# Raw scores of an attention unit written to memory in two halves instead of one transfer

## The chip, the cores and the metric

The kernel runs on one core of a Trainium2 chip. The metric is the device time of one execution in microseconds (us), as the median of several runs. Matrix products run on TensorE (PE), elementwise work on VectorE (DVE), ScalarE (ACT) and GpSimd (POOL); SyncE (SP) issues nearly all DMA transfers, in one queue that 16 DMA engines serve together.

## What is computed

The input x is 8 x 512 x 128 (batch, sequence, width), there are 16 heads of width 8, and everything is float32. Cut to what matters here, for each batch and head:

```python
AC = einsum('bihd,bjhd->bhij', q + u, k)           # content scores
BD = relative_shift(einsum('bihd,jhd->bhij', q + v, p))   # position scores, shifted
attn = softmax((AC + BD) / sqrt(d))
out = x + (attn @ val) @ Wf + bf                   # then a feed-forward layer with
                                                   # ternary weights, exact GELU, LayerNorm
def relative_shift(emb):                           # one zero column ahead of each row,
    padded = concatenate([zeros(b, h, l1, 1), emb], axis=-1)   # then reread with another pitch
    return padded.reshape(b, h, l2 + 1, l1)[:, :, 1:, :].reshape(b, h, l1, l2)
```

The relative shift is what the change touches. A 512 x 512 matrix of raw position scores gets a column of zeros, is laid out as rows of 513 numbers, and is reread, from number 512 on, as rows of 512.

## The kernel before, in words

A **unit** is one head of one batch, 128 in all. Its 512 x 512 scores are four tiles of 128 x 512. The program of each engine walks over bodies (one for each batch, and two more that drain the pipeline; those of batches 2 to 6 are a hardware loop), and in a body over 16 steps k, one for each head. The work of several units overlaps by lags written out by hand (`LAG_SCORE` 3, `LAG_EXP` 4, `LAG_PV` 5, `LAG_OUT` 7 steps, line 32).

The path of a unit n, handled at step k of body b:

- Step k, PE: `raw_scores` (L1101) makes the four raw tiles in the PSUM banks `act_ps` from `q_rows` and `pos_rows`. Two of the four are made ahead of `attend` (L1147, the product of probabilities and values of an older unit), two behind it.
- Step k, ACT: `raw_copy` (L609) copies each tile into `raw[:, k % 2, tile, 1:513]`, whose column 0 holds zeros. Each copy adds one to `raw_copied`. Ahead of the first copy ACT waits until the raw scores of unit n-2 are written, as they lie in the same half of `raw` (L607). `in_middle` can put other ACT work between the second and the third copy.
- Step k, SP: waits for all four copies (L407) and for the last reading of the ring's slot (L409), and writes 128 partitions x 4 tiles x 513 numbers, 8208 bytes in a row for each partition, to the DRAM buffer `raw_dram[k % 4]` (L410). The transfer adds 16 to `raw_written[slot]`.
- Step k+1, SP: waits for this to be written (L416) and reads it back with the pitch of 512 into `score` (L419), 1 MB again. Here the relative shift happens.
- Step k+3: PE makes the content scores (L1113), DVE adds them to `score` with a row maximum (L801) and subtracts the maximum (L811). Step k+4: PE transposes (L1129) and ACT takes the exponential (L617). Later steps multiply with the values and move the heads' output.

SP works its list in order. In a step it holds: the write of unit n (L410), the read of unit n-1 (L419), at even steps the two loads of `q_rows` for step k+2 (L366, in `load_q`), two loads of `k_rows` (L379, in `load_k`), at two of four steps four small moves of the heads' output (L443), and at some steps loads and stores of a batch (L346, L355, L450, L461). Whatever SP waits for also holds back all that stands behind it, and transfers are worked off by the DMA engines in the order of issue.

Of the kernel before, what the change touches and what calls it, by code (L numbers as in the profile page):

```python
# [17 lines left out]
P = 128  # L18
T = S // P
FT = F // P  # L20
UNITS = B * H
ROW = S + 1
RING = 4
# [118 lines left out]
def build(nc, x, wq, bq, wk, bk, wv, bv, wpos, wf, bf, u, v, gamma, beta, w_fc, ln_w, ln_b, w_proj, pe_t, out):  # L142
    ctx = ExitStack()
    with ctx:
# [23 lines left out]
        raw = sb("raw", [P, 2, T, ROW])  # L168
# [169 lines left out]
        @block.sync  # L338
        def _(sp):
            sp.dma_start(wpos_sb[:], wpos).then_inc(pos_w_loaded, 16)  # L340
            sp.dma_start(pe_sb, pe_t).then_inc(pos_w_loaded, 16)

            def load_x(b):
                if not (isinstance(b, int) and b == 0):
                    sp.wait_ge(k_stored, b * 32)
                sp.dma_start(x_prep[:], at(x, b).rearrange("(p t) d -> p t d", p=P)).then_inc(x_loaded, 16)  # L346

            def store_split(b, kinds):

                for kind in kinds:  # L350
                    sp.wait_ge(split_lo, b * 3 + kind + 1)
                    for part in range(2):
                        row = (2 * kind + part) * HD
                        rows = at(q_dram, b)[:, row:row + HD, :] if kind < 2 else at(k_dram, b)[:, :, part, :]
                        sp.dma_start(rows, split[:, kind, part, :].bitcast(F32)  # L355
                                     ).then_inc(q_stored if kind < 2 else k_stored, 16)

            def load_q(b, k):

                slot = k // 2 % RING  # L360
                sp.wait_ge(q_stored, b * 64 + 64)
                n = b * H + k
                if not (isinstance(n, int) and n < 2 * RING):
                    sp.wait_ge(content_done, (n - 2 * RING + 2) * T)
                for i in range(2):
                    sp.dma_start(q_rows[64 * i:64 * i + 64, slot, :].bitcast(F32),  # L366
                                 at(q_dram, b)[k + i].unsqueeze(1).to_broadcast([4 * HD, 2, S])).then_inc(q_loaded[slot], 16)

            def load_k(b, k):

                slot = k % RING
                if k == 0:
                    sp.wait_ge(k_stored, b * 32 + 32)
                n = b * H + k
                if not (isinstance(n, int) and n < RING):
                    sp.wait_ge(content_done, (n - RING + 1) * T)
                for part in range(2):
                    row = 64 * (k % 2) + 2 * HD * part
                    sp.dma_start(k_rows[row:row + 2 * HD, slot, :].bitcast(F32),  # L379
                                 at(k_dram, b)[k].rearrange("d r m -> (d r) m")).then_inc(k_loaded[slot], 16)  # L380

            load_x(0)
            for dst, src in ((wq_sb, wq), (wk_sb, wk), (wv_sb, wv)):
                sp.dma_start(dst[:], src).then_inc(prep_w_loaded, 16)
            sp.dma_start(bv_all[:], bv.partition_broadcast(P)).then_inc(prep_w_loaded, 16)

            sp.wait_ge(pos_lo, 1)
            for part in range(2):
                sp.dma_start(p_dram[:, :, part, :], split[:, 0, part, :].bitcast(F32)).then_inc(pos_stored, 16)
            sp.wait_ge(pos_stored, 2 * 16)  # L390
            sp.wait_ge(zeroed_pool, 1)
            for unit_row in range(2):
                for part in range(2):
                    row = 64 * unit_row + 2 * HD * (2 + part)
                    sp.dma_start(pos_rows[row:row + 2 * HD, unit_row:H:2, :].bitcast(F32),
                                 p_dram[unit_row:H:2].rearrange("h d r m -> (d r) h m")).then_inc(pos_loaded, 16)
            store_split(0, (0, 1, 2))
            sp.wait_ge(zeroed_dve, 1)
            load_q(0, 0)

            def body(b):
                for k, o in steps(b):
                    n = unit(b, k)

                    if n is not None:
                        slot = k % RING
                        sp.wait_ge(raw_copied, n * T + T)  # L407
                        if not (isinstance(n, int) and n < RING):
                            sp.wait_ge(shifted_read[slot], (turn(b, k, 0) + 1) * 16 - 16)  # L409
                        sp.dma_start(raw_dram[slot].rearrange("(p t m) -> p t m", p=P, m=ROW),  # L410
                                     raw[:, k % 2, :, :]).then_inc(raw_written[slot], 16)

                    m = unit(b, k, 1)
                    if m is not None:
                        slot = (k - 1) % RING
                        sp.wait_ge(raw_written[slot], turn(b, k, 1) * 16 + 16)  # L416
                        if not (isinstance(m, int) and m < RING):
                            sp.wait_ge(turned, (m - (RING - 1)) * T)
                        sp.dma_start(score[:, slot, :, :],  # L419
                                     raw_dram[slot][S:S + S * S].rearrange("(p t m) -> p t m", p=P, m=S)  # L420
                                     ).then_inc(shifted_read[slot], 16)

                    if has_units(b):
                        if k % 2 == 0 and k + 2 < H:
                            load_q(b, k + 2)
                        elif k + 2 == H and has_prep(b):
                            load_q(b + 1, 0)
                        load_k(b, k)

                    for half in range(2):  # L430
                        if unit(b, k, LAG_OUT + half) is None or (k - half - LAG_OUT) % GROUP != GROUP - 1:
                            continue
                        g = turn(b, k, LAG_OUT + half, GROUP)
                        gl = ((k - half - LAG_OUT) // GROUP) % GROUPS
                        if half == 0:
                            if gl == 0 and has_post(b):

                                sp.wait_ge(aux_filled, bank_index(b, "attn_out") + 1)
                            sp.wait_ge(heads_copied, g + 1)
                        dst, moved, first = ((o_sum, sums_moved, HD), (o_t, heads_moved, 0))[half]  # L440
                        for i in range(GROUP):
                            row = (gl * GROUP + i) * HD
                            sp.dma_start(dst[row:row + HD, :], heads_out[32 * i + first:32 * i + first + HD, gl % 2, :]  # L443
                                         ).then_inc(moved[gl % 2], 16)
                    if has_prep(b) and k == 0:
                        load_x(b + 1)
                    if has_post(b) and o == 8:
                        if has_tail(b) and not draining(b):
                            sp.wait_ge(aux_free, bank_index(b, "proj") + 1)
                        sp.dma_start(x_of(b - 1)[:], at(x, b - 1).rearrange("(p t) d -> p t d", p=P)).then_inc(post_x_loaded, 16)  # L450
                    if last_tail(b) and o == 9:
                        for t in range(0, T, 2):
                            sp.wait_ge(aux_free, bank_index(b, "proj") + (t + 2))
                            sp.dma_start(out[B - 1].rearrange("(p t) d -> p t d", p=P)[:, t:t + 2, :],
                                         y_out[:, t:t + 2, :]).then_inc(y_stored, 16)
                    elif has_tail(b) and o == 9:
                        if draining(b):
                            sp.wait_ge(late_y, 1)
                        else:
                            sp.wait_ge(aux_free, bank_index(b, "proj") + 1)  # L460
                        sp.dma_start(at(out, b - 2).rearrange("(p t) d -> p t d", p=P), y_out[:]).then_inc(y_stored, 16)  # L461
                    if has_prep(b) and 11 <= k <= 13:
                        store_split(b + 1, (k - 11,))

            bodies(sp, body)
            sp.wait_ge(y_stored, 16 * (B - 1) + 2 * 16)

# [81 lines left out]
        def _(act):  # L549
# [52 lines left out]
            def raw_copy(b, k, it):  # L602
# [1 line left out]
                if n is None:  # L604
                    return
                if it == 0 and not (isinstance(n, int) and n < 2):
                    act.wait_ge(raw_written[(k - 2) % RING], turn(b, k, 2) * 16 + 16)  # L607
                act.wait_ge(raw_done, n * T + (it + 1))
                nc.scalar.activation(raw[:, k % 2, it, 1:ROW], act_ps[it][:], ACT.Copy).then_inc(raw_copied, 1)  # L609

# [603 lines left out]
```

## Time and profile before

| what | value |
|---|---|
| median of 3 runs | 1052.12 us (1050.79 to 1052.73) |
| the profiled execution's own time | 1049.74 us |
| its span, first to last instruction | 1048.0 us |
| busy: PE / DVE / ACT / POOL | 80% / 70% / 62% / 12% of the span |
| DMA | 320.68 MB in 74694 packets, mean 306 GB/s |

The profile is one execution. A page gives the span in 40 equal slices; the share of DMA is the mean over 16 engines of the time in which they had a packet under way (it can read a little over 1, as packets overlap). The chain of work that ended last is followed back from the last instruction. A landing time is counted from the issue of a transfer to its completion. "SPq" is a DMA issue on SP.

### The profile page before, as it was taken

To read this page: it belongs to the slowest core of one execution; us is meant where nothing else is said; L and a number is where in the kernel's file an instruction comes from. 1 tells how busy PE (TensorE), PEld (TensorE's weight loads), DVE (VectorE), ACT (ScalarE), POOL (GpSimd) and SP (SyncE) were. 2 spreads that over 40 slices of the span, in tenths; PEclk is the share of its full clock that TensorE was granted. 3 is DMA by queue.
4 is the path that set the end of the run, shared out by engine and by line. 5 is a ranking of instruction groups with operands and counts; after the bars stand their busy time and mean duration, and the time that the engine had idled before them with its cause. 6 is when DMAs were issued, how large, how long until landed. Compare 5 with 4: busy or idle time off the path is not lost.

```text
span 1048.0 us, 17989 instructions
## 1 busy us (share of the span) xinstructions
PE 834.1 (80%) x4780; PEld 537.2 (51%) x4780; DVE 736.7 (70%) x2127; ACT 654.1 (62%) x1158; POOL 123.8 (12%) x316
## 2 busy tenths in 40 slices
PE   3478778887798878888788778898689887898966
PEld 1354445555565545655456445555456454565545
DVE  2266556796778857787587957788487875868774
ACT  3366656675776557666566656766477766766553
POOL 5001000130112101120011301012011110101000
PEclk9779989999999989999899998999899998999988
DMA  6798999999999989999899998999899999999910
GB/s 128 261 347 301 333 333 347 345 327 334 328 350 340 315 309 323 336 326 349 282 323 322 343 337 283 339 316 341 287 312 334 332 349 301 327 337 347 336 40 21
DMA packets 74694, 320.68 MB, mean 306 GB/s; under 512 B 15728, under 2 KB 17392, under 8 KB 41840
## 3 DMA queue, kind: packets, MB, share of 16 engines
q1 hardware_dynamic: 71632, 319.15, 91.8%
q10 hardware_dynamic: 2976, 0.66, 0.3%
q14 instruction: 66, 0.54, 0.2%
q8 instruction: 20, 0.33, 0.1%
HBM read 165.88 MB, written 149.68 MB: 301 GB/s over the span
## 4 chain that ended last, share of the span: by engine, by line
DMA 39%; PE 24%; SPq 13%; DVE 9%; issue 8%; ACT 6%; ACTq 1%; DVEq 0%; POOL 0%
DMA q_rows<-q_split 23%; DMA raw<-raw 12%; PE act_ps L1129 6%; PE pv_ps L1147 6%; PE act_ps L1101 5%; SPq L366 5%; SPq L443 3%; ACT raw L609 3%; PE ac_ps L1113 3%; SPq L379 3%; DVE score L801 3%; DVE score L811 2%; DMA q_split<-split 2%; SPq L419 1%; DVE stats L718 1%
## 5 line engine op out<-in xcount | busy, mean ns | idle before, releaser
L617 ACT ACTIVATE prob_t<-act_ps 128x512 f32<-128x512 f32 x512 | 288.0, 606 | 175.0 <-PE act_ps L1129 167.3
L811 DVE TENSOR_SCALAR score<-score,row_max 128x512 f32<-128x512 f32 x512 | 250.3, 509 | 194.7 <-PE ac_ps L1113 131.2
L609 ACT ACTIVATE raw<-act_ps 128x512 f32<-128x512 f32 x512 | 271.2, 607 | 179.0 <-PE act_ps L1101 174.2
L1129 PE MATMUL act_ps<-ident,score 128*128 128x128 f32 x2048 | 314.9, 290 | 67.5 <-DVE score L811 53.8
L801 DVE CUSTOM_DVE_ANT_0 score<-ac_ps,score 128x512 f32<-128x512 f32 x512 | 340.9, 685 | 10.5 <-DMA score<-raw 10.5
L1129 PEld LDWEIGHTS act_ps<-ident,score 128*128 128x128 f32 x2048 | 255.3, 149 | 180.7 <-issue 96.0
L1113 PE MATMUL ac_ps<-k_rows,q_rows 128*128 128x512 f32 x512 | 243.7, 504 | 24.1 <-DVE row_max L801 22.8
L1101 PE MATMUL act_ps<-pos_rows,q_rows 128*128 128x512 f32 x512 | 174.8, 445 | 88.7 <-DMA q_rows<-q_split 88.7
L1101 PEld LDWEIGHTS act_ps<-pos_rows,q_rows 128*128 128x128 f32 x512 | 93.7, 201 | 180.2 <-issue 89.5
L1147 PE MATMUL pv_ps<-prob_t,v_cols 128*32 128x512 f32 x1024 | 142.8, 633 | 0.8 <-ACT prob_t L617 0.8
L1113 PEld LDWEIGHTS ac_ps<-k_rows,q_rows 128*128 128x128 f32 x512 | 97.7, 201 | 55.9 <-DVE row_max L801 43.4
L493 POOL TENSOR_TENSOR newton<-rstd 128x4 f32<-128x4 f32 x60 | 14.4, 239 | 436.4 <-DVE var L749 433.3
L832 DVE COPY hid<-aux_ps 128x512 f32<-128x512 f32 x28 | 19.4, 692 | 46.4 <-PE aux_ps L1046 23.3
L801 DVE DVE_READ_ACCUMULATOR2_ANT row_max<- 128x1 f32 x512 | 43.0, 84 | 0.0
L1147 PEld LDWEIGHTS pv_ps<-prob_t,v_cols 128*32 128x32 f32 x1024 | 20.7, 109 | 41.9 <-issue 40.5
L508 POOL TENSOR_TENSOR split<-split 128x512 fp32r<-128x512 f32 x24 | 31.9, 1340 | 48.1 <-ACT split L589 48.0
L518 POOL TENSOR_TENSOR v_cols<-v_new,bv_all 128x128 f32<-128x128 f32 x32 | 13.6, 460 | 193.3 <-PE pv_ps L1147 191.8
L840 DVE RECIPROCAL o_sum<-o_sum 128x128 f32<-128x128 f32 x32 | 30.0, 945 | 0.0
L1046 PE MATMUL aux_ps<-fc_w,x2n_t 128*128 128x512 f32 x56 | 29.5, 610 | 0.0
L824 DVE COPY heads_out<-pv_ps 128x512 f32<-128x512 f32 x32 | 21.9, 685 | 6.6 <-PE pv_ps L1147 6.6
L536 POOL TENSOR_TENSOR x_post<-x_post,bf_all 128x512 f32<-128x512 f32 x7 | 9.0, 1284 | 144.1 <-DMA x_post<-L_attn_x 144.1
L1027 PEld LDWEIGHTS aux_ps<-proj_w,hid_t 128*128 128x128 f32 x192 | 22.4, 192 | 0.5
(108 smaller groups left out, 505.6 us busy)
## 6 DMA issues: line engine op xcount, KB each, us to landing
raw<-raw SPq DMA_DIRECT2D x128, 1026.0 KB, 7.3
score<-raw SPq DMA_DIRECT2D x128, 1024.0 KB, 9.7
q_rows<-q_split SPq DMA_DIRECT2D x128, 128.0 KB, 8.4
q_split<-split SPq DMA_DIRECT2D x32, 256.0 KB, 5.4
k_rows<-k_split SPq DMA_DIRECT2D x256, 32.0 KB, 7.5
k_split<-split SPq DMA_DIRECT2D x16, 256.0 KB, 8.0
x_prep<-L_attn_x SPq DMA_DIRECT2D x8, 256.0 KB, 5.4
o_sum<-heads_out SPq DMA_DIRECT2D x128, 16.0 KB
```

What stands on the lines that cost most here:

```text
L366: sp.dma_start(q_rows[64 * i:64 * i + 64, slot, :].bitcast(F32), at(q_dram, b)[k + i].unsqueeze(1).to_broadcast([4 * HD, 2, S])).then_inc( ...
L379: sp.dma_start(k_rows[row:row + 2 * HD, slot, :].bitcast(F32), at(k_dram, b)[k].rearrange("d r m -> (d r) m")).then_inc(k_loaded[slot], 16)
L443: sp.dma_start(dst[row:row + HD, :], heads_out[32 * i + first:32 * i + first + HD, gl % 2, :]).then_inc(moved[gl % 2], 16)
L508: nc.gpsimd.tensor_tensor(lo, lo.bitcast(F32), split[:, kind, 0, :].bitcast(F32), ALU.subtract).then_inc(split_lo, 1)
L609: nc.scalar.activation(raw[:, k % 2, it, 1:ROW], act_ps[it][:], ACT.Copy).then_inc(raw_copied, 1)
L617: nc.scalar.activation(prob_t[:, prob_slot((k - LAG_EXP) % H), jt, :], act_ps[jt][:], ACT.Exp, scale=SCALE).then_inc(exp_done, 1)
L801: nc.vector.tensor_tensor_reduce(out=s, in0=ac_ps[it % 2][:], in1=s, scale=1.0, scalar=LOWEST, op0=ALU.add, op1=ALU.max, accum_out=row_max ...
L811: nc.vector.tensor_scalar(s, s, row_max[:, c:c + 1], None, ALU.subtract).then_inc(shifted_max, 1)
L1101: nc.tensor.matmul(act_ps[it][:], q_rows[:, slot, it * P:(it + 1) * P], pos_rows[:, k, :], start=True, stop=True).then_inc(raw_done, 1)
L1113: nc.tensor.matmul(ac_ps[it % 2][:], q_rows[:, q_slot, it * P:(it + 1) * P], k_rows[:, slot, :], start=True, stop=True).then_inc(content_d ...
L1129: last = nc.tensor.transpose(act_ps[jt][:, it * P:(it + 1) * P], score[:, slot, it, jt * P:(jt + 1) * P], ident[:])
L1147: last = nc.tensor.matmul(pv_ps[32 * i:32 * i + 32, :], v_cols[:, jt, gl * GROUP + i, :], prob_t[:, prob_slot(gl * GROUP + i), jt, :], sta ...
```

## The change

The write is issued in two transfers of two tiles each. The first waits for two copies of the unit, the second for all four. Each adds 16 to the same semaphore, so those who wait for the write (the read of SP, and the copy of ACT two units later) wait for 32 for each turn of the ring. The wait for the slot's last reading now stands ahead of that for the copies.

```diff
                     if n is not None:
                         slot = k % RING
-                        sp.wait_ge(raw_copied, n * T + T)
                         if not (isinstance(n, int) and n < RING):
                             sp.wait_ge(shifted_read[slot], (turn(b, k, 0) + 1) * 16 - 16)
-                        sp.dma_start(raw_dram[slot].rearrange("(p t m) -> p t m", p=P, m=ROW),
-                                     raw[:, k % 2, :, :]).then_inc(raw_written[slot], 16)
+                        for t in range(0, T, 2):
+                            sp.wait_ge(raw_copied, n * T + (t + 2))
+                            sp.dma_start(raw_dram[slot].rearrange("(p t m) -> p t m", p=P, m=ROW)[:, t:t + 2, :],
+                                         raw[:, k % 2, t:t + 2, :]).then_inc(raw_written[slot], 16)

                     m = unit(b, k, 1)
                     if m is not None:
                         slot = (k - 1) % RING
-                        sp.wait_ge(raw_written[slot], turn(b, k, 1) * 16 + 16)
+                        sp.wait_ge(raw_written[slot], turn(b, k, 1) * 32 + 32)
...
                 if it == 0 and not (isinstance(n, int) and n < 2):
-                    act.wait_ge(raw_written[(k - 2) % RING], turn(b, k, 2) * 16 + 16)
+                    act.wait_ge(raw_written[(k - 2) % RING], turn(b, k, 2) * 32 + 32)
```

In memory nothing moves: of each partition's 8208 bytes the first transfer writes the first 4104, the second the rest.

## Rows read from the trace of the kernel before

**Rows 1.** The page: GB/s in 40 slices, packets, and the queues.

```profile
GB/s 128 261 347 301 333 333 347 345 327 334 328 350 340 315 309 323 336 326 349 282 323 322 343 337 283 339 316 341 287 312 334 332 349 301 327 337 347 336 40 21
DMA packets 74694, 320.68 MB, mean 306 GB/s; under 512 B 15728, under 2 KB 17392, under 8 KB 41840
...
q1 hardware_dynamic: 71632, 319.15, 91.8%
q10 hardware_dynamic: 2976, 0.66, 0.3%
```

**Rows 2.** The page: the chain that ended last, by engine and by line.

```profile
DMA 39%; PE 24%; SPq 13%; DVE 9%; issue 8%; ACT 6%; ACTq 1%; DVEq 0%; POOL 0%
DMA q_rows<-q_split 23%; DMA raw<-raw 12%; PE act_ps L1129 6%; PE pv_ps L1147 6%; PE act_ps L1101 5%; SPq L366 5%; SPq L443 3%; ACT raw L609 3%; PE ac_ps L1113 3%; SPq L379 3%; DVE score L801 3%; DVE score L811 2%; DMA q_split<-split 2%; SPq L419 1%; DVE stats L718 1%
```

**Rows 3.** Waits of SP's queue: us in total, times, longest us.

```profile
SPq L410 <- ACT raw L609: 200.7, 72, 6.9
SPq L419 <- DMA raw<-raw: 37.5, 44, 3.4
...
SPq L409 <- ACT raw L609: 8.1, 11, 1.4
```

**Rows 4.** The chain in time, 478 to 520 us: start, length, what.

```profile
483.32 10.10 DMA raw<-raw
...
495.16 11.31 DMA q_rows<-q_split
...
506.60 1.22 PE act_ps L1101 x2
507.82 1.87 PE pv_ps L1147 x8
```

**Rows 5.** Windows: us, five engines' busy time, PEclk, DMA share, GB/s.

```profile
60.00:980.00 920.00, 762.16 (x4436) 490.03 (x4435) 678.12 (x1960) 602.91 (x1076) 105.75 (x296) 0.94 0.98 327
513.80:516.80 3.00, 3.00 (x20) 1.67 (x19) 2.19 (x8) 2.74 (x4) 0.00 (x0) 1.00 1.05 304
...
527.10:528.00 0.90, 0.42 (x4) 0.42 (x4) 0.90 (x4) 0.00 (x0) 0.67 (x3) 1.00 0.98 405
```

**Rows 6.** Lines 410 and 609: duration ns min/median/max, and line 410's landing.

```profile
L410 SPq DMA_DIRECT2D raw<-raw x128: 327/350/593, 35.2 to 985.6; - x128
...
DMA to landing us min/median/max: 5.3/7.3/10.9
...
L609 ACT ACTIVATE raw<-act_ps x512: 578/601/692, 33.1 to 984.2; 128x512 f32<-128x512 f32 x171
```

**Rows 7.** Timeline, 500 to 540 us.

```profile
501.18 0.36 SPq L410 DMA_DIRECT2D raw<-raw  x1
501.64 0.37 SPq L419 DMA_DIRECT2D score<-raw  x1
...
507.43 1.09 ACT L609 ACTIVATE raw<-act_ps 128x512 f32<-128x512 f32 x2 [6.74 <-PE act_ps L1101]
...
512.58 0.36 SPq L410 DMA_DIRECT2D raw<-raw  x1
```

**Rows 8.** Windows, columns of rows 5: stretches ahead of a raw write's traffic.

```profile
86.63:89.39 2.76, 2.76 (x20) 2.39 (x16) 0.29 (x1) 1.62 (x3) 0.00 (x0) 0.76 0.63 257
103.26:105.32 2.06, 1.55 (x11) 1.00 (x9) 2.06 (x5) 2.06 (x6) 1.28 (x1) 1.00 0.04 14
...
387.31:390.37 3.06, 3.06 (x24) 2.00 (x20) 1.08 (x4) 2.07 (x4) 0.00 (x0) 0.84 0.14 44
509.47:513.43 3.96, 3.96 (x25) 2.37 (x22) 1.64 (x5) 2.29 (x4) 0.00 (x0) 0.78 0.10 31
...
632.40:636.63 4.23, 4.23 (x27) 2.63 (x24) 1.94 (x5) 2.27 (x4) 0.00 (x0) 0.80 0.16 55
...
757.30:760.49 3.19, 3.19 (x16) 2.56 (x12) 0.49 (x2) 1.68 (x3) 0.00 (x0) 0.52 0.07 24
...
888.60:889.50 0.90, 0.90 (x10) 0.16 (x8) 0.90 (x4) 0.88 (x2) 0.00 (x0) 1.00 0.13 27
```

## The prediction

> **What bounds the kernel now.** I read the page's slices first. From the second to the 38th slice the 16 DMA engines move 261 to 350 GB/s [rows 1]; over 60 to 980 us their mean share is 0.98 at 327 GB/s [rows 5]. No compute engine comes near that. So the kernel moves bytes for most of its time, and a change that moves the same bytes can only fill what idle time the DMA engines have, or make the bytes dearer.
>
> Second, the chain that ended last: DMA 39%, with the loads of q_rows 23% and the raw writes 12%; SP's issues are 13% [rows 2]. In time [rows 4] one turn looks so: a raw write takes 10.1 us from issue to landing (SP waits for it before it may issue the read of the shifted scores), then the load of q_rows takes 11.3 us, though it is only 128 KB, because it stands in the queue behind the large transfers. Then PE has its operand, makes two raw tiles, does `attend` for 1.87 us, makes the other two, ACT copies, and SP writes again. Who shortens the queue ahead of the q load shortens this turn.
>
> Third, SP's own waits: it waits for ACT's copies 200.7 us ahead of L410 in 72 places and 8.1 us ahead of L409 in 11 [rows 3], so in 83 of 128 units SP is there first; in the other 45 it comes late and finds the copies done. 128 x 8.2 us is the span, so a unit is 8.2 us.
>
> Fourth, windows just ahead of a raw write. In the timeline [rows 7] the first two copies of one unit end at 508.52, and SP issues the write at 512.58, behind the fourth. The first half could be issued at 508.6. The traffic begins some 0.85 us after the issue, so the stretch to look at is 509.47 to 513.43, and there the DMA engines are at 0.10 [rows 8]. I looked at this stretch for every unit and found 14 with more than half a microsecond of idle time (stretch times one minus share). That is where the change can work.
>
> **The change, part by part.**
>
> *Early issue.* The ordinary case is four copies in a row of 601 ns each [rows 6], so the first half goes out about 1.0 us earlier. In most units this buys nothing by itself: the queue still holds older transfers, and the half only waits there. In the 14 stretches there is idle time. A half is 0.525 MB; a raw write that all engines work on together moves 304 GB/s [rows 5], so a half fills at most 1.73 us. Five stretches have more idle time than that: 2.06 x 0.96 = 1.98, 3.06 x 0.86 = 2.63, 3.96 x 0.90 = 3.56, 4.23 x 0.84 = 3.55 and 3.19 x 0.93 = 2.97 us [rows 8]; they give 5 x 1.73 = 8.7 us. The other nine (first 2.76 x 0.37 = 1.02, last 0.90 x 0.87 = 0.78 [rows 8]) add up to 8.2 us. Upper end of the gain: 16.9 us. Lower end: near 0. A load has landed only when the slowest of 16 engines is through, and the share of 0.07 to 0.16 in the long stretches is one to two and a half engines that are never idle there. If it is those stragglers that PE waits for, time filled on the others is worth nothing; only the stretch at 103 us (0.04, under one engine) has about 1 us for everybody. I take 10 us: stragglers share memory with the others, so what the others do early frees it for them later, but not all of it.
>
> *More packets.* The write has 128 rows of 8208 bytes before and 256 of 4104 after, and each of 16 engines reports one more completion: 128 + 16 = 144 packets more for each unit, times 128 = 18432, or 1152 for each engine. What a packet costs beyond its bytes: the small queue q10 has 2976 packets of 222 bytes on average in 0.3% of 16 x 1048 us = 50.3 us, so 16.9 ns each [rows 1]. At the fastest rate that I find, 405 GB/s over 16 engines at a share of 0.98, or 25.8 GB/s for one [rows 5], 222 bytes take 8.6 ns, which leaves 8.3 ns (5.5 to 11.1 with the rounding of 0.3%). Upper end: 1152 x 11.1 = 12.8 us; middle 1152 x 8.3 = 9.6 us. Lower end: 0, if the engines are slowed by something they share, as an engine's own overhead then hides in others' turns. For that speaks that one engine moves 327 / 0.98 / 16 = 20.9 GB/s over the whole [rows 5], a fifth under what it can do. I take 6 us, near the middle, a bit over half of 9.6.
>
> *One more issue on SP.* 350 ns for the issue [rows 6] and about 0.1 us between two [rows 7]: 0.45 us. In 83 units it falls into SP's wait for the third and fourth copy, and costs nothing. In 45 it delays the second half, the read, the q and k loads and the small moves by 0.45 us each. What hides this is the queue itself: when they are issued the engines still have 1 to 2 MB ahead of them, 3 to 6 us. Also SP's wait for the raw landing (37.5 us in 44 places [rows 3]) absorbs part. Without that cover: SP's issues are 13% of the chain, 0.13 x 128 x 0.45 = 7.5 us. Lower end 0. I take 1 us, nearest to the queue's share of 0.98.
>
> *The waits.* The wait for the slot's reading moves ahead of the copies; that reading was issued three units before, so it is long done, 0. SP's read of unit n-1 now needs both halves; the second is issued when the whole was, with less left to write, so it lands no later: 0, at worst the 0.45 us counted above. ACT's wait for the write of unit n-2 has over 7 us of cover (median landing 7.3, a unit 8.2 [rows 6]) and two units of time: 0. The second wait holds nothing on SP that the first did not hold before.
>
> **Sum:** -10 + 6 + 1 = -3 us. The profiled execution took 1049.74 us (span 1048.0 and 1.7 around it), so it would be 1046.7; the runs' median stands 2.4 above it, at 1052.12, and my forecast for the median is 1049.
>
> **A rule against the change.** The row shows that a raw write lands in 5.3 us at least [rows 6], where its bytes take 1.05 MB / 304 GB/s = 3.45, so about 1.85 us of a landing are not bytes. The Trainium skill, "DMA: Bandwidth & Descriptors", section "Bandwidth", says to batch transfers to 1 MiB or more, and its fit (section "Anatomy of one DMA — SWDGE (gpsimd) path", another issue path than this kernel's) gives 2.0 us fixed to each transfer. By that, were the halves paid one after the other, every unit would be 2.0 us dearer, an estimate of 256 us in all.
>
> **The rivals.**
>
> *1. The packets cost more than the gaps give (slower).* Place: the slowest DMA engine, which is nearly always busy. Price: gain only 1 us (stretch at 103 us), packets 9.6, SP 1: +9.6 us, 1062. It decides from the point where a packet's own cost passes 10 us / 1152 = 8.7 ns with my gain, or 1 / 1152, next to nothing, if the stragglers rule. For it: the one or two engines that stay busy in all long stretches; chains end in DMA. Against it: the shared limit above. Chance 0.30.
>
> *2. Fixed time of each transfer paid in series (much slower).* 1.85 us [rows 6] for each of 128 units gives +237 us; if only in the 44 places where SP waits for the landing [rows 3], +81. Against it: the next large transfer is issued 0.46 us behind the raw write [rows 7] and both are under way together, so the fixed parts overlap. This is the mechanism of the page above. Chance 0.02.
>
> *3. Nothing to be measured.* The halves mostly wait in a full queue, gain and cost are both a few us, and cancel: 1050 to 1054. In 45 units the two halves go out back to back anyway, so there the change doesn't do what it says. Chance 0.22.
>
> *4. The gaps are filled fully and packets are free.* -16.9 + 0: 1035. For it: the rows on the rate. Against it: the stragglers. Chance 0.11.
>
> **How the numbers follow.** A measurement of this kernel can tell about 0.2% (2.1 us) from no change. The forecast (net gain 2 to 8 us) has 0.35. Faster is forecast and rival 4, less what of them falls within 2.1 us and rounding: 0.46. Same 0.22. Slower: rivals 1 and 2, 0.32. The range goes from 1039 (most of rival 4's gain) to 1063 (rival 1 with its middle price, 1062); rival 2 and the far end of rival 4 are left out. The forecast's own range is 1044 to 1050.
>
> **What the profile after would show.** Right: 256 issues at L410's place of about 350 ns each; packets up by 18432 to about 93100; queue 1's share up by at most a point; SP's total wait ahead of the copies split in two, the second about 1 us each; the share of DMA in the long stretches (at the start of the bodies) up from 0.1 to 0.3 to 0.6; the q load's 23% of the chain smaller. Wrong, towards rival 1: the same bytes at fewer GB/s in mid-span (under 325), the chain's steps on q_rows no shorter than 11.3 us, gaps filled and the span yet not shorter. Wrong, towards rival 3: the gaps are filled and others of the same size open elsewhere. Rival 2 would show in waits of SP for raw landings far over 37.5 us.

## The result and the profile after

The changed kernel takes 1034.16 us (10 runs, 1023.8 to 1042.72) beside 1052.69 of the kernel before (10 runs). The ratio is 0.9812, with a 95% interval from 0.9779 to 0.9846. That is 1.9% faster, where 1049 with a range from 1039 to 1063 was forecast: the sign was right, and the size lies outside the range. The profiled execution took 1034.13 us with a span of 1032.3, so it is 15.6 us shorter than the one before. The mean granted clock of TensorE was 0.934 before and 0.935 after in these two executions, so it doesn't explain the difference.

The page after: GB/s in 40 slices, packets, two queues, and the chain by engine and by line.

```profile
GB/s 126 275 357 333 317 343 336 342 309 342 318 325 336 324 346 322 335 357 323 323 320 347 338 340 302 334 337 329 339 314 338 344 338 302 321 349 353 329 35 21
DMA packets 93107, 320.53 MB, mean 310 GB/s; under 512 B 17776, under 2 KB 19440, under 8 KB 76656
...
q1 hardware_dynamic: 90064, 319.16, 92.5%
q10 hardware_dynamic: 2976, 0.66, 0.3%
...
PE 32%; DMA 29%; DVE 12%; SPq 11%; issue 9%; ACT 5%; ACTq 1%; DVEq 0%; POOL 0%; POOLq 0%
DMA q_rows<-q_split 19%; PE act_ps L1130 9%; PE pv_ps L1148 7%; DMA raw<-raw 7%; PE act_ps L1102 6%; PE ac_ps L1114 5%; SPq L366 3%; DVE score L802 3%; DVE score L812 3%; ACT raw L610 2%; SPq L379 2%; DMA score<-raw 2%; SPq L444 2%; SPq L355 2%; SPq L420 1%
```

Against [rows 1, 2]: the same bytes in about 18400 packets more; in the chain the transfers fell from 39% to 29% of the span, the q load from 23% to 19%, the raw write from 12% to 7%. In mid-span the rate rose a little, by the same window as in [rows 5] (the last three columns are PEclk, the DMA share and GB/s):

```profile
60.00:980.00 920.00, 774.72 (x4515) 496.99 (x4513) 685.92 (x1989) 609.97 (x1091) 106.02 (x296) 0.94 0.99 332
```

332 / 327 is 1.015, as much as the span shrank (1048.0 / 1032.3 = 1.015). The share reads 0.99 where it read 0.98. One hundredth of this window is 9 us of all 16 engines, over half of what was gained, so this row can't tell whether idle time was filled. SP's waits (L410 and L411 hold the waits for copies and the two issues, L420 the read):

```profile
SPq L411 <- ACT raw L610: 132.3, 113, 4.1
SPq L410 <- ACT raw L610: 47.4, 24, 4.5
...
SPq L420 <- DMA raw<-raw: 15.1, 18, 2.3
```

Before, SP waited 37.5 us for the raw write to land [rows 3]; now 15.1. PE's waits for q_rows, first in the kernel before and then in the changed one:

```profile
PE act_ps L1101 <- DMA q_rows<-q_split: 88.7, 45, 6.3
...
PE act_ps L1102 <- DMA q_rows<-q_split: 67.0, 36, 5.4
```

The same turn of the chain as in [rows 4], in the kernel after: start, length, what.

```profile
481.82 7.37 DMA raw<-raw
...
490.83 10.83 DMA q_rows<-q_split
...
501.79 0.73 PE act_ps L1102 x2
502.51 1.40 PE pv_ps L1148 x8
```

The landing of the raw write took 10.10 us there. Here the second half, 513 KB of it, takes 7.37, and the q load takes 10.83 in place of 11.31. In this turn the transfers for which somebody waits come in sooner after their issue. halves_late below warns against taking that for the cause: it has this too, and almost none of the gain.

### The profile page after: what moved, and what is told of

It reads as the page before. It is cut to its first block, busy times and chain, and to the rows that moved or that the text cites. A ratio compares the mean times of both kernels' runs of the same rounds, so it can differ in the third digit from the quotient of the medians.

```text
span 1032.3 us, 18137 instructions
## 1 busy us (share of the span) xinstructions
PE 831.8 (81%) x4780; PEld 534.8 (52%) x4780; DVE 733.7 (71%) x2127; ACT 653.2 (63%) x1158; POOL 124.0 (12%) x316
## 2 busy tenths in 40 slices
DMA packets 93107, 320.53 MB, mean 310 GB/s; under 512 B 17776, under 2 KB 19440, under 8 KB 76656
## 3 DMA queue, kind: packets, MB, share of 16 engines
q1 hardware_dynamic: 90064, 319.16, 92.5%
## 4 chain that ended last, share of the span: by engine, by line
PE 32%; DMA 29%; DVE 12%; SPq 11%; issue 9%; ACT 5%; ACTq 1%; DVEq 0%; POOL 0%; POOLq 0%
DMA q_rows<-q_split 19%; PE act_ps L1130 9%; PE pv_ps L1148 7%; DMA raw<-raw 7%; PE act_ps L1102 6%; PE ac_ps L1114 5%; SPq L366 3%; DVE score L802 3%; DVE score L812 3%; ACT raw L610 2%; SPq L379 2%; DMA score<-raw 2%; SPq L444 2%; SPq L355 2%; SPq L420 1%
## 5 line engine op out<-in xcount | busy, mean ns | idle before, releaser
L719 DVE BATCH_NORM_STATS2 stats<-hid 128x6 f32<-128x512 f32 x32 | 20.5, 679 | 3.1 <-ACT hid L644 3.1
```

## The experiments

Each kernel was timed in five rounds beside the kernel before. Ratios are to that one, with 95% intervals; its own median was 1053 to 1054 us for the first eight kernels below and 1065 to 1068 for the others, so times are compared within a group alone. One chip gave both levels (1053.32 and later 1067.78), so the difference is no property of a chip, and no run explains it. A diff is to the changed kernel where nothing else is said.

### Is it the early start or the smaller pieces, and where does it pay?

**changed_again**, no edit.

> The changed kernel itself, unedited, as the measure for its neighbours on this chip. Both theories: ratio to the kernel before near 0.981 (1033 us beside 1053).

1035.9 us beside 1053.86, ratio 0.9829 (0.9800 to 0.9859).

**halves_late**: both halves behind the fourth copy.

```diff
-                            sp.wait_ge(raw_copied, n * T + (t + 2))
+                            sp.wait_ge(raw_copied, n * T + T)
```

> Two halves, but both issued only behind the fourth copy: the packets and SP's extra issue stay, the early start goes. Theory A (the gain is the early start, which fills idle time of the DMA engines; packets and the extra issue cost something between 0 and 10 us): 1052 to 1063 us, ratio 1.000 to 1.010. Theory B (smaller packets or transfers move better through the DMA engines, the start matters little): about as the changed kernel, 1033 to 1040 us, ratio 0.98 to 0.988.

1050.33 us, 0.9968 (0.9939 to 0.9997). The early start is what gains, 14.4 us beside changed_again. But the 18432 packets and 128 issues more don't cost the 7 us of my sum; together they bring 0.3%, if anything. Waits and chain of halves_late:

```profile
SPq L420 <- DMA raw<-raw: 12.0, 14, 2.3
...
PE act_ps L1102 <- DMA q_rows<-q_split: 82.5, 35, 5.5
...
PE 32%; DMA 25%; SPq 13%; DVE 11%; issue 9%; ACT 4%; DVEq 0%; ACTq 0%
```

SP's wait at the read fell already here, as far as in the changed kernel, and the transfers' share of the chain from 39% to 25%, further than there. The median landing of the q load is 7.3 us, where it was 8.4 before. None of these is what the time follows, and the landing of the raw write was not what held the kernel before. PE's wait for q_rows fell little.

**early_only_at_k0**, whose diff stands here, and **early_but_k0**, with (T if k == 0 else t + 2).

```diff
-                            sp.wait_ge(raw_copied, n * T + (t + 2))
+                            sp.wait_ge(raw_copied, n * T + (t + 2 if k == 0 else T))
```

> The first half is early at step 0 of each body alone (8 units, where the longest stretches of idle DMA engines stood, as ACT's GELU or other work stands near); in the other 120 units both halves wait for the fourth copy. Theory A with the gain where my prediction put it (long stretches at units 48, 64, 80 and 96 and smaller ones at 16 and 112): 4 x 1.73 + 2.7 = about 9.6 us under the kernel with late halves everywhere. Theory A2 (the gain is spread over all units, as a second of earlier work in each of the 83 units where SP waits): 1 to 2 us under it. Theory B: no difference to it.

> The opposite: early first half in 120 units, late at step 0 of each body. Theory A with the gain in the long stretches: 7 to 10 us slower than the changed kernel (1040 to 1043 us). Theory A2 (gain spread over all units): within 2 us of the changed kernel. Theory B: no difference to it.

1049.91 us, 0.9974 (0.9944 to 1.0003), and 1034.67 us, 0.9827 (0.9796 to 0.9858). This fells the place where I had put half of the gain. Early at step 0 alone is worth nothing that can be measured (halves_late took 1050.33); early everywhere else is worth all of it. The windows show part of the why. Each pair of rows is step 0 of a body and step 1 (from a microsecond behind the last raw copy of one unit to that of the next; columns as in [rows 5]), first with late halves:

```profile
508.70:522.60 13.90, 8.42 (x46) 4.25 (x44) 5.79 (x17) 4.90 (x10) 0.00 (x0) 0.75 0.76 259
522.60:531.00 8.40, 7.43 (x56) 4.34 (x48) 4.56 (x14) 7.25 (x10) 0.00 (x0) 1.00 1.01 317
...
750.90:764.10 13.20, 8.59 (x41) 4.53 (x43) 5.47 (x15) 4.84 (x10) 0.00 (x0) 0.74 0.81 278
764.10:772.70 8.60, 7.62 (x56) 4.34 (x48) 4.76 (x16) 7.33 (x10) 0.00 (x0) 1.00 1.00 309
```

and with the early half at step 0:

```profile
500.30:512.60 12.30, 8.12 (x38) 5.15 (x38) 5.40 (x16) 4.45 (x8) 0.00 (x0) 0.87 1.02 334
512.60:522.70 10.10, 9.12 (x64) 5.29 (x62) 6.26 (x19) 8.43 (x11) 0.00 (x0) 1.00 0.84 266
...
742.80:754.90 12.10, 8.20 (x39) 5.19 (x40) 5.58 (x16) 4.46 (x8) 0.00 (x0) 0.88 0.93 310
754.90:764.80 9.90, 8.93 (x62) 5.15 (x62) 6.07 (x19) 8.38 (x11) 0.00 (x0) 1.00 0.85 274
```

The gap is filled as I said (share 0.76 to 1.02, and 0.81 to 0.93), and the idle time stands in step 1 instead (1.01 to 0.84, 1.00 to 0.85). By such windows of the bodies of batches 1 to 7 (length times one less share, summed), the idle time at step 0 is 12.6 us with late halves and 3.9 with the early half at step 0, and that at step 1 is 2.1 and 9.5. Step 0 got shorter in the two bodies shown, but not over all seven: their steps 0 and 1 take 146.5 us in sum with late halves and 152.4 with the early ones. In step 1 TensorE is busy for all but a microsecond of the stretch, so TensorE sets its pace, and not the bytes. The gap was moved one step on.

Step 0 of early_but_k0, in the same two bodies, tells the rest. Its halves are late there:

```profile
493.10:505.00 11.90, 8.17 (x39) 5.18 (x39) 5.43 (x16) 4.46 (x8) 0.00 (x0) 0.86 0.98 330
...
731.60:746.00 14.40, 10.17 (x44) 6.71 (x44) 7.17 (x21) 5.05 (x9) 0.00 (x0) 0.76 0.93 310
```

The gap is smaller nevertheless (5.8 us over the seven bodies beside 12.6), and nothing reopens at step 1. The seven bodies' steps 0 and 1 move 48.4 MB beside 44.2 with late halves, in 152.0 us beside 146.5. The steps 2 to 15 between them, six times, take 582.8 us beside 602.8, 20 us less. What was moved at steps 0 and 1 isn't left for them: 4.2 MB at the 333 GB/s of this kernel is 13 us of the 20, an estimate. Of the rest 3 us is idle time, and the others are not taken apart. These are sums from one profiled execution of each kernel.

**early_even_steps** and **early_odd_steps**. SP issues the q load at even steps only. The diff is for even steps; for odd ones the test is k % 2 == 1.

```diff
-                            sp.wait_ge(raw_copied, n * T + (t + 2))
+                            sp.wait_ge(raw_copied, n * T + (t + 2 if k % 2 == 0 else T))
```

> First half early only at even steps, which are those where SP issues the load of q_rows behind the write. Theory D (the q load's landing is what is shortened, as the chain's largest item is this load): nearly the whole gain, 1033 to 1039 us. Theory A2 in its plain form (each unit alike): half the gain, 1041 to 1045 us.

> First half early only at odd steps, where no q load stands behind the write. Theory D: little gain, 1046 to 1052 us. Theory A2: half the gain, 1041 to 1045 us.

1040.98 us, 0.9869 (0.9835 to 0.9904), and 1050.32 us, 0.9957 (0.9928 to 0.9986). Odd steps give no more than late halves do. Even steps give 1.0% over them, some two thirds of the whole early gain (0.9968 to 0.9829 is 1.4%, in another group), though it is half of the units. Odd steps came out in theory D's range (the q load's landing is what is shortened), even steps between the ranges of the two theories, so D is borne out in part.

**three_and_one** and **quarters**. The diff is three_and_one's; quarters have ((0, 1), (1, 2), (2, 3), (3, 4)), and 64 where the waits for the write say 32.

```diff
-                        for t in range(0, T, 2):
-                            sp.wait_ge(raw_copied, n * T + (t + 2))
+                        for t, e in ((0, 3), (3, 4)):
+                            sp.wait_ge(raw_copied, n * T + e)
                             sp.dma_start(raw_dram[slot].rearrange("(p t m) -> p t m", p=P, m=ROW)[:, t:e, :],
```

> First transfer three tiles behind the third copy, second one tile behind the fourth: same count of issues and packets as the halves, an early start of only 0.5 us in the usual unit but with more bytes, and no help in units where ACT does other work between copies two and three. Theory A2 by the time of the first start (queue must not run dry): half the gain or less, 1040 to 1048 us. If what counts is how few bytes are left behind the fourth copy (the queue's tail ahead of the q load): as the halves or better, 1030 to 1036 us.

> Four transfers of one tile each, each issued as soon as its tile is copied. Late halves took 0.997 of the kernel before, so the extra packets and issue seem to be free, and the early start gives all of the gain, in the 120 units outside step 0. Theory A2 (each unit's early bytes matter, free packets): the first quarter goes out 1.8 us ahead of the fourth copy, half of the bytes one tile earlier than now: 1020 to 1033 us, faster than the halves. Theory C (packets and SP's issues are only free up to a point: three extra issues are 1.35 us of SP per unit, packets of 2052 bytes): 1036 to 1055 us, slower than the halves.

1057.26 us, 1.0036 (1.0003 to 1.0068), and 1162.56 us, 1.1038 (1.0995 to 1.1080). Both lie outside every range that was set for them. Quarters are not a little slower than halves but 12%. By the window of [rows 5] their engines are as full as before and move far less:

```profile
60.00:980.00 920.00, 713.10 (x3954) 455.23 (x3952) 601.14 (x1751) 543.25 (x965) 95.59 (x267) 0.91 0.98 294
```

So the same bytes are dearer in quarters. A quarter of three_and_one's bytes are such pieces of 2052 bytes, so it can't say what its shorter lead is worth.

### What does the lead buy?

**q_first_whole**: the kernel before, not split, with the q load ahead of the write. The diff is to the kernel before. **q_first_halves**: the changed kernel with the same edit. The load comes ahead of SP's wait for the copies as well, so it is issued earlier and not only ahead in the queue; the runs don't part the two.

```diff
                     n = unit(b, k)
+                    if has_units(b):
+                        if k % 2 == 0 and k + 2 < H:
+                            load_q(b, k + 2)
+                        elif k + 2 == H and has_prep(b):
+                            load_q(b + 1, 0)
                     if n is not None:
...
                     if has_units(b):
-                        if k % 2 == 0 and k + 2 < H:
-                            load_q(b, k + 2)
-                        elif k + 2 == H and has_prep(b):
-                            load_q(b + 1, 0)
                         load_k(b, k)
```

> The kernel before (whole write), with one edit: at even steps the two loads of q_rows are issued ahead of the raw write instead of behind the write and the read, so they no longer stand behind 2 MB in the queue. Nothing is split. Theory D (what the early half brings is an earlier landing of the q load, the chain's largest item): faster than the kernel before by at least what the split gave, 1015 to 1035 us; the waits of PE for q_rows (88.7 us in 45 places before) nearly gone. Rival A2 (what the split brings is earlier bytes in the queue, whoever they are for): the loads are 0.26 of 2.4 MB, so little: 1045 to 1055 us.

> The changed kernel with the same edit. Theory D: the two edits serve the same wait, so they don't add: within 5 us of q_first_whole, and the early half then brings nothing more. Rival A2: they are separate, and this one is 15 us or more faster than q_first_whole.

1034.6 us beside 1067.78, 0.9681 (0.9644 to 0.9717), and 1022.0 us, 0.9549 (0.9503 to 0.9595), the fastest kernel of this study. Moving two small loads up gives more than the split. The window of [rows 5] and queue 1 on the page of q_first_whole:

```profile
60.00:980.00 920.00, 769.75 (x4521) 500.63 (x4520) 685.78 (x1993) 614.36 (x1088) 107.81 (x296) 0.95 0.97 333
...
q1 hardware_dynamic: 71632, 319.15, 91.5%
```

No idle time was filled, as far as these traces tell: 91.5% of its span of 1027.4 us is 940.1 us of packets on all engines, with 87.3 left over, where the kernel before has 91.8% of 1048.0, or 962.1, and 85.9 left over [rows 1]. The same packets with the same bytes took 22 us less. The two traces are of different groups, and why the packets got cheaper no run shows. So when small loads enter the queue is a lever apart from its idle time. But my expectation that the split would then bring nothing fell: it brings 12.6 us more, short of the 15 that the rival had asked for. The waits of q_first_whole show for what,

```profile
SPq L425 <- DMA raw<-raw: 144.9, 77, 5.0
SPq L416 <- ACT raw L611: 96.1, 52, 4.9
...
PE act_ps L1103 <- DMA q_rows<-q_split: 4.6, 1, 4.6
```

and those of q_first_halves:

```profile
SPq L417 <- ACT raw L612: 79.3, 78, 3.9
SPq L426 <- DMA raw<-raw: 63.8, 46, 4.1
```

With the q load out of the way PE hardly waits for it (88.7 us before, one wait of 4.6 now), and the next wait takes its place: SP stands 144.9 us ahead of the read, waiting for the raw write to land. The split more than halves that, as it seems because only half of the bytes are left to write behind the fourth copy.

**halves_from_third**, then **changed_third**, **halves_late_again** and **from_third_again** beside each other. The first half still holds two tiles, but waits for three copies.

```diff
-                            sp.wait_ge(raw_copied, n * T + (t + 2))
+                            sp.wait_ge(raw_copied, n * T + (3 if t == 0 else T))
```

> The changed kernel, but its first half (still two tiles) waits for three copies instead of two: same packets, same issues, an early start of about 0.5 us instead of 1.0 in the usual unit, and none in units where ACT does other work between copies two and three. Theory E (each tenth of a microsecond by which half of the bytes are out of the way ahead of the last copy shortens the landing of the write and the q load): about half of the gain over the late halves, ratio 0.988 to 0.993. If the whole first microsecond is needed, or the units with other ACT work carry the gain: 0.994 to 0.998, as the late halves.

> The changed kernel unedited, beside the next two on one chip, since the last chips' kernel before took 1067.8 us, 14 us more than on the first two, and halves_from_third has no neighbour there. Theory E (gain in proportion to the lead): 0.980 to 0.983 where the base takes 1053 us; on a slower chip perhaps 0.97 to 0.98.

> Both halves behind the fourth copy. Theory E: 1.2 to 1.8% slower than the changed kernel on the same chip. If the lead matters less on a slower chip: under 1%.

> First half behind the third copy. Theory E: halfway between the two, 0.6 to 0.9% slower than the changed kernel. If the first half microsecond of lead is all that is needed: within 0.3% of the changed kernel.

halves_from_third took 1049.56 us beside 1067.78, 0.9848 (0.9818 to 0.9879), with no neighbour in its group. In the last group: changed 1041.59 us, 0.9763 (0.9719 to 0.9807); from the third copy 1051.4 us, 0.9872 (0.9830 to 0.9915); late 1062.85 us, 0.9966 (0.9935 to 0.9997), all beside 1065.25. With the packets equal, half the lead gives 54% of the gain in time (11.45 of 21.26 us). Late halves are 2.0% slower than changed_third and those from the third copy 0.9%, both a little over the upper ends of their ranges, but in the expected order: the gain follows the lead. Late halves came out at 0.997 a second time.

How the lead gains, the pages of late and early halves show twice, with the packets equal: halves_late and changed_again, then halves_late_again and changed_third. For each, queue 1 and the median landing of the q load:

```profile
q1 hardware_dynamic: 90064, 319.16, 91.4%
q_rows<-q_split SPq DMA_DIRECT2D x128, 128.0 KB, 7.3
...
q1 hardware_dynamic: 90064, 319.16, 93.0%
q_rows<-q_split SPq DMA_DIRECT2D x128, 128.0 KB, 7.6
...
q1 hardware_dynamic: 90064, 319.16, 91.5%
q_rows<-q_split SPq DMA_DIRECT2D x128, 128.0 KB, 7.6
...
q1 hardware_dynamic: 90064, 319.16, 92.5%
q_rows<-q_split SPq DMA_DIRECT2D x128, 128.0 KB, 7.7
```

The spans are 1051.3, 1027.5, 1061.5 and 1043.2 us. Share times span is the packets' time: 960.9 and 955.6, then 971.3 and 965.0. What is left of the span, 90.4 and 71.9, then 90.2 and 78.2, fell by 18.5 of 23.8 us and by 12.0 of 18.3. (The first pair's profiled executions lie 24 us apart, more than the medians' 14.4, and their clocks too, 0.927 and 0.947; the second pair's clocks are 0.931 and 0.936.) So most of the early start's gain is time in which engines stood idle and no longer do, and the q load doesn't land sooner after its issue. It is not all: from_third_again, with 92.5% of 1049.9 us, leaves 78.7, as little as with the full lead and at half the gain. What the second half of the lead gives is packet time (971.2 to 965.0), and why is open.

### Why quarters are dear

**quarters_late**: as quarters, all four behind the fourth copy. **quarters_cut_at_512**: the same, cut at other places. **read_quarters**: the kernel before, its read of the shifted scores in four transfers. The three parts of the diff are theirs in this order: the first to quarters, the second to quarters_late (its source side, cut at the same lo and hi, is left out), the third to the kernel before (the waits for the read say 64 where they said 16).

```diff
-                            sp.wait_ge(raw_copied, n * T + e)
+                            sp.wait_ge(raw_copied, n * T + T)
...
-                            sp.dma_start(raw_dram[slot].rearrange("(p t m) -> p t m", p=P, m=ROW)[:, t:e, :],
+                            lo, hi = t * S, (e * S if e < T else T * ROW)
+                            sp.dma_start(raw_dram[slot].rearrange("(p j) -> p j", p=P)[:, lo:hi],
...
-                        sp.dma_start(score[:, slot, :, :],
+                        for t in range(T):
+                            sp.dma_start(score[:, slot, t:t + 1, :],
```

> Four transfers of a tile each, all issued only behind the fourth copy. The early quarters took 1.104 of the kernel before. If the price is the packets of 2052 bytes and the three extra issues: this takes the same or more, 1155 to 1175 us. If the early start of quarters did harm by itself: near the kernel before, 1050 to 1070 us.

> As the late quarters (1.145 of the kernel before), but the 8208 bytes of a partition are cut at 2048, 4096 and 6144 bytes instead of at multiples of 2052, so that the pieces begin at the same place within a 16 byte grid as the row; count of packets and issues are the same. If the price of quarters is the odd start addresses: 1.00 to 1.03 of the kernel before. If it is the number of packets and issues: 1.13 to 1.16 again.

> The kernel before with the whole write, but the read of the shifted scores in four transfers of 2048 bytes per partition, issued one behind the other (their start addresses are multiples of 2048). If the price of late quarters is SP's three extra issues and the packets' number: 1.10 to 1.15 as there. If it belongs to writes of 2052 bytes alone: 1.00 to 1.02.

1225.42 us, 1.1447 (1.1389 to 1.1505); 1120.83 us, 1.0523 (1.0482 to 1.0564); 1105.83 us, 1.0370 (1.0334 to 1.0405). The last two lie between the ranges set for them, so each theory holds in part. The early start seems to help quarters as well (1.145 to 1.104, though in two groups). The price of pieces has two parts. Three more issues for each unit and 55296 more packets (126928 in the queue instead of 71632) cost 5% in the writing and 4% in the reading direction. The cuts at multiples of 2052 bytes instead of 2048 cost another 9%, with counts unchanged (quarters_late, then quarters_cut_at_512):

```profile
60.00:980.00 920.00, 697.74 (x3736) 447.86 (x3736) 572.60 (x1667) 515.97 (x916) 89.53 (x254) 0.88 0.97 277
...
60.00:980.00 920.00, 723.51 (x4115) 458.74 (x4114) 628.83 (x1822) 564.23 (x1005) 97.29 (x280) 0.93 0.97 304
```

That is 277 beside 304 GB/s at the same share of 0.97. The edit changes where the pieces start and also their lengths (2048 in place of 2052 bytes, the last 2064), in SBUF and in DRAM alike; which of these counts is open. Which part of the first price is SP's queue and which the packets was not taken apart. Nor was it settled why the halves, cut at 4104 bytes, pay neither.

## Why the prediction was wrong

*Early issue, -10 us.* This is the step that failed: "In most units this buys nothing by itself", with all of the gain put into 14 idle stretches and capped by what a half can fill there. Measured, 14.4 us between late and early halves (21.3 in the later group), none of it from the early half at step 0, where four of the five long stretches stood, and most of it from ordinary even steps. What the runs showed in its place: a half issued a microsecond earlier in ordinary steps leaves less idle time on the engines (12.0 of 18.3 us in the second pair of pages), much of it at step 0, where the half itself is late. There more bytes are moved while other engines set the pace, and fewer are left for steps 2 to 15, which get shorter. That the last follows from the first is my reading; the bytes and the lengths are measured. Landings are not the cause: the q load's median is 7.3 and 7.6 us late, 7.6 and 7.7 early. My lower end, near 0, is what filling the long gaps themselves was worth, though not for the reason given there: what was filled reopened a step later.

*What bounds the kernel.* I wrote that "a change that moves the same bytes can only fill what idle time the DMA engines have, or make the bytes dearer". That did well for the split, whose gain is mostly idle time, and missed a third way: with the q load first the same packets took 940.1 us in place of 962.1. The second view, the chain, pointed at that load, and I even wrote that who shortens the queue ahead of the q load shortens the turn, but the sum had no term for it.

*More packets, +6 us, and one more issue, +1 us.* Measured together -3.4 us (-6.4 to -0.3) where the sum has +7: the lower ends of 0 were nearer. Taking the packet price from small packets of another queue was a step without ground: for three times the packets it gives 29 us at its middle and 38 at its upper end, where late quarters lost 158 (with SP's issues in it), and 53 when cut at multiples of 2048 bytes.

*The waits, 0.* I said that the second half would land no later. It lands earlier: SP's wait at the read went from 37.5 to 15.1 us. That alone was worth little (late halves have 12.0 and gain 0.3%). With the q load moved the same wait is the larger one, and the split takes 81 us from it (144.9 to 63.8).

*Rivals.* The first (packets dearer than the gaps give) is refuted for halves and true of quarters. The second, fixed time in series, did not happen: SP's wait for landings fell. The Trainium skill, "DMA: Bandwidth & Descriptors", section "Bandwidth", says to batch to 1 MiB or more. Transfers of 513 KB were free here (0.997 twice), and those of 256 KB cost 4 to 14%, so these runs agree with it at the second cut and not at the first. The third, nothing to be measured, is refuted by the interval; its sign, gaps of the same size opening elsewhere, came true for the early half at step 0 alone. The fourth, 1035 us, has nearly the measured time and is right that packets are free and idle time is filled. It has the place wrong as the forecast has, so its number is in part luck.

*What the page showed.* Packets came out at 93107 (about 93100 was said), the q load's share of the chain fell, SP's 113 waits at L411 last 1.17 us on average (132.3 / 113), about the time of two copies (1.2 us), where the prediction's lead was 1.0.

## What to carry to other kernels

When one queue is nearly full, ask first whose transfer somebody waits for and what stands ahead of it; moving a small load up was worth 3.2% here, more than splitting the write (1.7 to 2.4% in its three groups). Issue a large write as its parts become ready, as long as the pieces stay large: the gain follows the lead, but quarters in place of halves cost seven times what the halves had given. Idle time at a place where another engine sets the pace is no gain to be had there: the early half at the gap only moved it a step on. The early halves of ordinary steps emptied part of the same gap, and it was the ordinary steps that got shorter. A share of 0.98 or 0.99 over a long window is too coarse for a change of 1.5%; take packet time and what is left of the span from the page.

## What the runs showed of the hardware that was not expected

Halving 8208-byte packets to 4104 bytes cost nothing (0.9968 and 0.9966), quartering them to 2052 cost 14.5% with three more issues for each unit in it, and moving the cuts to multiples of 2048 bytes took 9 points of this away (1.1447 to 1.0523). The Trainium skill, "DMA: Bandwidth & Descriptors", section "How a descriptor splits into AXI transactions", has a piece that doesn't start at a multiple of 256 bytes begin its first transaction at the multiple below it, with transactions of 256 bytes from there on. By that the two cuts would be nearly alike, since the rows themselves start 8208 bytes apart and so mostly off that grid in both. The measurement doesn't agree with that: they are 9 points apart. Whether a finer grid of the starts or the pieces' lengths make the difference is open.

The same 71632 packets took 962.1 us of 16 engines in the kernel before and 940.1 in q_first_whole, though nothing but the place of two small loads was changed; the cause is open.
